# Tree stage: loads of the second weights and zero fills issued between the chunks of the descent

## The diff under test

The 53 loads and fills keep their shapes. They are issued in parts: the nine loads of `WP` behind the loads for chunk 3, the six of `WG` behind chunks 4 (one), 5 (two), 6, 7 and 8 (one each), all the biases behind chunk 9, four fills of `WG` behind each of chunks 10 to 13, and the seven of `WP` behind chunk 14. ScalarE's eight zero stores move into its chunk loop, one at the head of each of the chunks 2 to 9.

```diff
--- before.py
+++ after.py
@@ -2378,20 +2378,26 @@
                     if c >= 2:
                         sp.wait_ge(S["h_turned"], c - 1)
                     sp.dma_start(hs[:, c % 2, 0:real(c)], h_in[:, MC * c:MC * c + real(c)]).then_inc(S[f"h_staged{c % 2}"], 16)
-                    if c == 1:
-                        for v, rows in ((w2v, slice(0, 64)), (b2v, slice(64, 65))):
-                            for k in range(PAIRS):
-                                up, kids = 2 ** (2 * k), 2 ** (2 * k + 1)
-                                here = slice(PBASE[k], PBASE[k] + kids)
-                                sp.dma_start(WP[rows, here, 1, :], v[:, kids - 1:2 * kids - 1, :]).then_inc(S["w2_loaded"], 16)
-                                for a in range(2):
-                                    sp.dma_start(WP[rows, PBASE[k] + a:PBASE[k] + kids:2, 0, :], v[:, up - 1:2 * up - 1, :]).then_inc(S["w2_loaded"], 16)
+                    if c == 3 or c == 9:
+                        v, rows = (w2v, slice(0, 64)) if c == 3 else (b2v, slice(64, 65))
+                        for k in range(PAIRS):
+                            up, kids = 2 ** (2 * k), 2 ** (2 * k + 1)
+                            here = slice(PBASE[k], PBASE[k] + kids)
+                            sp.dma_start(WP[rows, here, 1, :], v[:, kids - 1:2 * kids - 1, :]).then_inc(S["w2_loaded"], 16)
                             for a in range(2):
-                                sp.dma_start(WG[rows, :, a, :], v[:, 2 * GROUPS - 1 + a:4 * GROUPS - 1:2, :]).then_inc(S["w2_loaded"], 16)
-                            for a in range(4):
-                                sp.dma_start(WG[rows, :, 2 + a, :], v[:, 4 * GROUPS - 1 + a:8 * GROUPS - 1:4, :]).then_inc(S["w2_loaded"], 16)
-                        for k in range(GROUPS // 2):
+                                sp.dma_start(WP[rows, PBASE[k] + a:PBASE[k] + kids:2, 0, :], v[:, up - 1:2 * up - 1, :]).then_inc(S["w2_loaded"], 16)
+                    for a in range(2):
+                        if c == 4 + a or c == 9:
+                            v, rows = (w2v, slice(0, 64)) if c < 9 else (b2v, slice(64, 65))
+                            sp.dma_start(WG[rows, :, a, :], v[:, 2 * GROUPS - 1 + a:4 * GROUPS - 1:2, :]).then_inc(S["w2_loaded"], 16)
+                    for a in range(4):
+                        if c == 5 + a or c == 9:
+                            v, rows = (w2v, slice(0, 64)) if c < 9 else (b2v, slice(64, 65))
+                            sp.dma_start(WG[rows, :, 2 + a, :], v[:, 4 * GROUPS - 1 + a:8 * GROUPS - 1:4, :]).then_inc(S["w2_loaded"], 16)
+                    if 10 <= c < 14:
+                        for k in range(4 * (c - 10), 4 * (c - 10) + 4):
                             sp.dma_start(WG[65:128, 2 * k:2 * k + 2, :, :].rearrange("p g n o -> p (g n o)"), Z0[0:63, 0:768]).then_inc(S["w2_loaded"], 16)
+                    if c == 14:
                         for k in range(NPAIR // 6):
                             sp.dma_start(WP[65:128, 6 * k:6 * k + 6, :, :].rearrange("p g n o -> p (g n o)"), Z0[0:63, 0:768]).then_inc(S["w2_loaded"], 16)
 
@@ -2535,12 +2541,12 @@
                 act.sem_inc(S["b_scaled"], 2)
                 act.wait_ge(S["init"], NINIT)
                 zv = sorted_x.rearrange("(p t) c -> p (t c)", p=128)
-                for k in range(NZ):
-                    act.dma_start(zv[:, ZW * k:ZW * k + ZW], Z0[:, :]).then_inc(S["zeroed"], 16)
                 act.wait_ge(S["w_turned"], 1)
                 nc.scalar.copy(W1[0:64, 0:NODES], pX[0:64, 0, 0:NODES]).then_inc(S["w_out"], 1)
 
                 for i in range(NCHUNK):
+                    if 2 <= i < 2 + NZ:
+                        act.dma_start(zv[:, ZW * (i - 2):ZW * (i - 2) + ZW], Z0[:, :]).then_inc(S["zeroed"], 16)
                     act.wait_ge(S["logits"], i + 1)
                     if i >= 2:
                         act.wait_ge(S["g_raw"], i - 1)
```

## The computation

```python
current = zeros(T)                                   # node of each token, 0 is the root
for _ in range(8):
    score = einsum('td,td->t', x, w1s[current]) + b1s[current]
    current = current * 2 + (score > 0) + 1          # descent
path_weights = gelu(abs(logits))                     # one for each of the 8 levels
for i in range(8):
    out += (einsum('td,tdo->to', x, w2s[nodes_i]) + b2s[nodes_i]) * path_weights[:, i]
```

## The kernel as it stood

| | |
|---|---|
| median of 3 runs | 4198.61 us (4191.21 to 4204.34) |
| the profiled execution's own time | 4186.22 us |
| its span | 4184.4 us |
| tree stage | from 3638 us to the end |
| 3730 to 3830 us (descent): busy | PE 71.24, DVE 94.59, ACT 21.28 of 100 us; granted clock 0.76 |
| 3830 to 3931 us (scatter): busy | POOL 68.98 of 101 us |
| 3931 to 4156 us (tile loop): busy | PE 186.10, DVE 192.19, ACT 102.19 of 225 us; granted clock 0.96 |

### Profiler output for the unedited kernel

One profiled execution on the slowest core, in us unless ns is written; L12 is line 12 of the kernel. 1 busy time (PEld: TensorE's weight loads), 2 busy tenths in 40 slices (PEclk: granted clock), 3 DMA queues, 4 the chain that ended last, 5 costly groups with the idle time before them and its releaser, 6 DMA issues. The chain is left out here.

```text
span 4184.4 us, 61280 instructions
## 1 busy us (share of the span) xinstructions
PE 3328.6 (80%) x22648; PEld 1688.7 (40%) x22649; DVE 2690.6 (64%) x4527; ACT 2261.0 (54%) x4791; POOL 702.1 (17%) x696
## 2 busy tenths in 40 slices
PE   7549999999999999964878888749995997544385
PEld 6224333444334343333443434323334775333253
DVE  1528889888888889956777777424442333246386
ACT  1138989898889889952556555613332331211143
POOL 1220111111111111120000000024430001102654
PEclk7559999999999999986999998969997798766698
DMA  2041001111010010021000000143323122440112
GB/s 46 1 110 28 21 21 29 31 34 36 21 31 21 21 31 21 21 53 44 9 8 9 10 8 10 36 106 73 78 55 99 35 47 46 122 94 23 31 33 60
DMA packets 114675, 168.46 MB, mean 40 GB/s; under 512 B 67635, under 2 KB 92596, under 8 KB 106444
## 3 DMA queue, kind: packets, MB, share of 16 engines
q1 hardware_dynamic: 99764, 153.24, 16.2%
q0 software_dynamic: 5248, 5.71, 0.5%
q10 hardware_dynamic: 9393, 5.88, 0.5%
HBM read 86.55 MB, written 40.19 MB: 30 GB/s over the span
## 5 line engine op out<-in xcount | busy, mean ns | idle before, releaser
L1003 DVE TENSOR_REDUCE att_NM<-att_ring 121x1 f32<-121x1024 f32 x1088 | 1259.1, 1214 | 187.1 <-PE att_ring L850 185.9
L924 ACT ACTIVATE att_ring<-att_ring,att_NM 121x1024 f32<-121x1024 f32 x1088 | 1184.3, 1089 | 176.4 <-DVE att_NM L1003 170.7
L848 PE MATMUL att_ring<-att_q,att_k 64*121 64x512 f32 x2176 | 1182.9, 652 | 58.0 <-ACT att_ring L924 29.3
L850 PE MATMUL att_ring<-att_q,att_k 64*121 64x512 f32 x2176 | 1183.0, 652 | 0.0
L848 PEld LDWEIGHTS att_ring<-att_q,att_k 64*121 64x121 f32 x2176 | 354.1, 189 | 750.1 <-ACT att_ring L924 529.4
L1377 ACT ACTIVATE gqa_PT<-gqa_ring 121x484 f32<-121x484 f32 (+3 forms) x912 | 359.4, 450 | 199.6 <-PE gqa_ring L1304 132.6
L1421 DVE TENSOR_REDUCE gqa_NM<-gqa_ring 121x1 f32<-121x484 f32 (+1 forms) x720 | 375.0, 578 | 120.6 <-PE gqa_ring L1281 80.1
L850 PEld LDWEIGHTS att_ring<-att_q,att_k 64*121 64x121 f32 x2176 | 354.2, 189 | 0.0
L1304 PE MATMUL gqa_ring<-gqa_QS,gqa_KS 128*121 128x484 bf16 (+3 forms) x912 | 271.3, 328 | 35.9 <-ACT gqa_PT L1377 23.1
L1281 PE MATMUL gqa_ring<-gqa_KS,gqa_QS 128*121 128x484 bf16 (+1 forms) x720 | 253.5, 377 | 41.2 <-ACT gqa_PT L1377 19.1
L1761 DVE TENSOR_TENSOR moe_hh<-moe_sg,moe_p 128x484 f32<-128x484 f32 x204 | 134.3, 658 | 201.4 <-ACT moe_sg L1698 201.4
(11 more groups left out here) (444 smaller groups left out, 5140.4 us busy)
## 6 DMA issues: line engine op xcount, KB each, us to landing
moe_xw<-route_weights SPq DMA_DIRECT2D x17, 968.0 KB, 7.2
att_k<-att_k SPq DMA_DIRECT2D x32, 512.2 KB, 6.4
att_q<-att_q SPq DMA_DIRECT2D x32, 512.2 KB, 8.3
n_T<-h SPq DMA_DIRECT2D x40, 192.0 KB, 4.1
by_freq<-stu_Yf SPq DMA_DIRECT2D x32, 160.0 KB
stu_YT<-by_freq SPq DMA_DIRECT2D x8, 640.0 KB, 5.6
moe_fs<-x_moe SPq DMA_DIRECT2D x4, 1028.5 KB, 10.4
sel_X<-in_x SPq DMA_DIRECT2D x4, 1024.0 KB
```

The source lines that it names most:

```text
L848: nc.tensor.matmul(to[0:TT, 0:512], lo[0:64, par, TT * t:TT * t + TT], mlo[0:64, par, CK * ck:CK * ck + 512], start=True, stop=True)
L850: nc.tensor.matmul(to[0:TT, 512:1024], hi[64:128, par, TT * t:TT * t + TT], mhi[64:128, par, CK * ck + 512:CK * ck + 1024], start=True, st ...
L924: nc.scalar.activation(to[0:TT, :], to[0:TT, :], ACT.Exp, bias=NM[0:TT, turn % 2, g, ck:ck + 1], accum_out=SS[0:TT, turn % 2, g, ck:ck + 1 ...
L1003: nc.vector.tensor_reduce(NM[0:TT, turn % 2, g, ck:ck + 1], slot("score", turn, n)[0:TT, :], AX.X, ALU.max, negate=True).then_inc(S["max_r ...
```

## Forecast, written ahead of the run

The prediction took the bound to be SP's run of DMA issues delaying chunk 2, with VectorE's 7.30 us chunks after it. 6.2 + 52.2 - 1.0 = 57.4 us off the 4198.6 us median gave 4141.2 us, range 4126 to 4160.

## Timing with the edit

The kernel now needs 1.5% less time.

The changed kernel takes 4134.55 us in the median of four runs (4130.25 to 4148.46), the kernel before 4194.91 in the median of its own four. The ratio is 0.9853 with a 95% interval of 0.9831 to 0.9875. That is 60.4 us less, or 1.5%, where 57.4 were forecast and 4141.2 us was the predicted time.

A forecast was written before the change was run, and what follows sets the result against it.

The forecast's parts named there:

- Zero stores: Stage start: without eight stores ahead of the copy of W1, first scores at 3645.4 instead of 3651.6, worth 6.2 us.
- Their place in the loop: ScalarE's chunks 2 to 9: one store each, 1.07 us, covered by spare time; cost nothing, 8.6 us if uncovered.
- The gap: Between chunks 1 and 2: VectorE's 52.2 us wait for counts closes whole if no later load is late.
- The tight place: Chunk 4's xs behind WP: issued about 3665.3, landing 3667.9 to 3672.6, stall none to 2.1 us; 1 us taken.
- SP's pace: SP's issue costs: WP 11.2 us, each WG load 3.0, a chunk's two loads 1.9 at the longest; landing 7.3 at worst.
- Ring order: DMA queue: later loads don't overtake; behind 4 us of w2 backlog chunk 4's xs lands in 6.6 us, costing 1.4.
- The signs: Signs of being wrong included TensorE's xs waits at chunks 4 to 6 over 5 us and SP issuing without gaps.
- After the descent: Scatter and tile loop: everything after the first scatter, near 3783, shifted and otherwise the same; no cost.
- Queueing behind w2: Rival, SP's chunk loads: w2 and zero stores make blocks up to twice as long; up to 21 us, 4149 us; chance 0.17.
- The first xs: Rival, stage start: xs lands in 7.3 us instead of 2.6, first part gives 1.5 us; 4146 us; chance 0.05.
- SP did not become the bound: Rival, descent: SP's issues at three times their length take 234 us, 52 us slower than before; 4250 us; chance 0.02.
- Neither the scatter nor the tile loop was held: Rival, after the descent: a formerly early load holds scatter or tile loop, no gain; about 4199 us; chance 0.02.

The follow-up runs named there:

- The repeat: The changed kernel run once more, nothing altered: median 4133.27 us, ratio 0.986 to the kernel before, stage 488.3 us.
- experiment 1: Against the kernel before, only the zero stores moved into ScalarE's chunk loop, the 53 DMAs left ahead of chunk 2: 4184.28 us, ratio 1.0002.
- Experiment 2: Against the changed kernel, the eight zero stores put back ahead of the copy of W1, loads and fills still spread: 4138.09 us, ratio 0.9888.
- experiment 3: Against the changed kernel, all 15 loads of w2 in one block behind chunk 3: 4150.87 us, ratio 0.9923, stage 507.0 us.
- experiment 5: Against the kernel of experiment 1, all 53 DMAs in one block behind the last chunk's loads: 4128.33 us, ratio 0.9862.
- experiment 4: Against the changed kernel, ScalarE issues chunk loads 2 to 16, SP's 53 DMAs in one block behind chunk 1: 4131.11 us, ratio 0.9883.

## Review

### Why the prediction was right

- **The sum.** Forecast 57.4 us, measured 57.5 us in the stage and 60.4 in the medians. The predicted 4141.2 us lies 6.7 above the measured median, well inside the range. The repeat gave 4192.75 - 4133.27 = 59.5 us. In the stage the 57.5 us are 6.1 at the first PR, 52.3 for the gap, less 0.6 at chunk 0 and 0.3 after the descent. Stage and medians differ by no more than the timed runs of one kernel do.
- **Zero stores.** Forecast 6.2 us at VectorE's first chunk; measured 18.6 - 12.5 = 6.1. The landing of xs was taken as 2.6 us, and it was 2.54. But the term belongs to the change only in company of the other: alone it is worth 3.5 (experiment 1), which the prediction did not say.
- **Their place in the loop.** Taken at nothing, 1.07 us each if not covered. They took 0.34 to 0.42 us each, and ScalarE's waits before its copies were for TensorE and VectorE.
- **The gap.** Forecast 52.2 us. From the second PR instruction to the third it took 59.6 us before and takes 7.3 now, 52.3 less, so all of it came back; the 0.4 us that VectorE still waits are at chunk 0, another place. Experiment 2 alone has the same 52.3.
- **The tight place.** It was put at chunk 4, with an issue 3665.3 - 3637.9 = 27.4 us into the stage and a landing between 30.0 and 34.7. Measured were 27.3 and 34.1, the late end. The issue time is right by luck: chunk 3's loads went out 17.6 us into the stage and not 15.1, because the second chunk's scores ran at the slow clock and the transposes behind them came later, and WP held SP for 8.5 us and not 11.2. No stall followed, since TensorE's clock rose while it worked: 5.9 us from xs to the counts instead of 7.9 left 1.1 us, and at the slow clock throughout it would have been 0.9 short. The microsecond kept for it was instead lost at chunk 0, 0.6 us between the first two PR instructions, by scores at the slow clock. That was not forecast, and that the two are of like size is luck.
- **SP's pace.** The prediction took the WP block at 11.2 us and a chunk's own two loads at 1.9 at the longest. Measured were 8.5 us for WP with three zero stores issued near it in place of eight (3663.41 to 3671.89), and up to 5.89 + 0.60 for the two loads, where by my reading the queue's backlog appears, while the WG issue itself shows 0.6 to 0.9 us in place of 3.0 in all but one case. The worst landing was 9.8 us and not 7.3. SP had done the last w2 load of chunk 8 at 3699.29, 27.4 us after chunk 4's xs went out, where 1.9 x 5 + 3.0 x 6 = 27.5 were forecast; 1.7 us of the 27.4 are a pause ahead of chunk 8's xs, so this agreement is in part luck too.
- **Ring order.** The prediction had 6.6 us for the landing of chunk 4's xs behind w2, and 1.4 us lost at the slow clock. The landings are 6.9 us in the change and 7.4 in experiment 3, against 2.6 in the median where nothing stands ahead (experiment 5). Alone they do not tell the order in the queue from full engines, since on ScalarE's queue the landing rose to 7.7 at worst as well; the first packets do, 3.6 to 4.8 us after the issue against 1.2 to 1.4 for the same chunks there. The Trainium skill ("DMA: Bandwidth & Descriptors", Queues, rings and completion order) says that each DMA engine takes the descriptors in ring order, but that a later one may finish its write before an earlier one; what waits for all earlier writes of the engine is the increment of the semaphore. The packets agree with the ring order. One reading of the prediction does not hold: the load at 3707.03, which took 7.27 us, stood behind the zero fills and not behind the 4 us of w2 from which the 6.6 were worked out, and its first packet moved 1.8 us after the issue. That the two numbers are close shows nothing.
- **The signs.** Two of its signs of being wrong appeared. TensorE's waits for xs at chunks 4 to 6 sum to 2.54 + 3.00 = 5.54 us, over the 5 named, and SP issued without a gap from the loads of chunk 3 to those of chunk 7. Neither cost VectorE anything. The signs were set on engines off the chain; only VectorE's own wait would have told a loss.
- **After the descent.** From VectorE's last PR to the end it is 355.9 us before and 356.2 after. Nothing was given back there.
- **The rivals.** Queueing behind w2 is real but fits into the descent's slack; it took a block of 25.8 us to turn it into a loss (experiment 3). The first xs was not late: it landed after 2.54 us. SP did not become the bound: its w2 part, 27.4 us for chunks 4 to 8, had five chunks of 7.3 us to fit into. Neither the scatter nor the tile loop was held, since the time after the last PR is the same.

### What to carry to other kernels

In this kernel one queue issued both the next chunk's small load and a long block for a later stage, and the first waited for the second. Look for the load with the long landing behind a run of issues in the chain, and move the block behind the loop's last load or the small loads to another queue; here both gave what careful spreading gave. Before adding up two gains on one path, ask which of them the other hides: a first chunk 6 us earlier was worth 4.4 to 6 us with the gap gone, and nothing but a longer wait with it there.

### What was not expected of the hardware

A DMA instruction's own time on its queue was no property of that DMA. The same 121 KB load took 0.44 us on SP with an idle queue and 5.89 us with 512 KB of 256-byte pieces ahead of it, and 0.45 to 0.54 us on ScalarE's queue while the engines were at a share of 1.24. Eight stores of 462 KB took 1.0 us each in a row and 0.34 to 0.42 one by one in the changed kernel; in experiment 4, behind chunk loads on the same queue, 0.6 to 1.7.

The zero fills, which cover 63 partitions, kept the DMA share under 0.6 while SP issued them back to back. A window of experiment 1 in that stretch (last three figures: clock, share, GB/s):

```profile
3700.00:3702.00 2.00, 0.00 (x0) 0.00 (x0) 0.00 (x0) 0.00 (x0) 0.00 (x0) 0.50 0.57 167
```

The Trainium skill ("DMA: Bandwidth & Descriptors", Why a DMA increments its semaphore by 16 and not by 1) says that a DMA is split over the largest number of engines up to 16 that divides its outermost sizes, here the partitions. By that rule it is 9 for 63, and 9/16 is 0.56. The share agrees, 0.56 to 0.59 from 3686 to 3702 us; no run here filled 64 partitions to test it. It would explain, which is not shown, why xs behind the fills took 7.27 us before and 9.6 in experiment 1 although the engines were not full on average. Its first packet moved already 1.8 and 1.4 us after the issue, which I read as some engine being free at once and only the last packets late.
